# Graph network on one core: a relational ring of sixteen pairs of gathered tiles, and the tile's number in the job word

**Profile.** The page is one execution under the profiler, slowest core; times in us unless marked ns, Lnnn a source line. Parts: engine busy times, 40 slices in busy tenths (PEclk is TensorE's granted clock), DMA queues, the critical chain, the costliest instruction groups (busy, mean ns, idle before and its releaser), DMA issues.

```text
span 4976.1 us, 117082 instructions
## 1 busy us (share of the span) xinstructions
PE 3461.7 (70%) x28494; PEld 2512.7 (50%) x28494; DVE 2886.1 (58%) x10496; ACT 1578.3 (32%) x4098; POOL 2663.3 (54%) x2838
## 2 busy tenths in 40 slices
PE   3555446666766776666664788876888777887886
PEld 2322234444444454444443666665666665666665
DVE  6555554555555665555556666665666565666666
ACT  1000004555555245555552222222222222222221
POOL 4666635555555345555554555554555554555553
PEclk7666668999899899999996888888888897888888
DMA  2111146666667356666663333333333332333332
GB/s 56 43 35 38 38 142 171 171 172 175 172 173 174 88 160 174 173 174 174 173 172 103 98 101 97 98 97 91 99 95 96 95 97 77 91 91 91 94 90 83
DMA packets 386474, 576.30 MB, mean 116 GB/s; under 512 B 134783, under 2 KB 272434, under 8 KB 386164
## 3 DMA queue, kind: packets, MB, share of 16 engines
q0 software_dynamic: 155264, 442.19, 31.9%
q1 hardware_dynamic: 176106, 123.75, 8.6%
q10 hardware_dynamic: 54794, 6.81, 0.9%
HBM read 531.36 MB, written 41.07 MB: 115 GB/s over the span
## 4 chain that ended last, share of the span: by engine, by line
issue 22%; PE 20%; DVE 18%; DVEq 13%; another core or an unknown queue 8%; ACT 2%; POOL 1%; DMA 0%; ACTq 0%; POOLq 0%
PE bank L1308 10%; DVE ht L1956 4%; PE bank L1295 4%; DVE rings L2014 3%; DVE region L2021 3%; DVEq L2021 2%; DVEq L2014 2%; DVEq L804 2%; PE bank L1237 2%; DVE region L1966 2%; PE bank L1283 2%; DVE ht L1943 2%; DVEq L788 1%; DVEq L222 1%
## 5 line engine op out<-in xcount | busy, mean ns | idle before, releaser
L690 POOL DMA_INDIRECT gring<-h_rows,gidx x1248 | 1194.6, 957 | 951.2 <-issue 455.2
L1308 PE MATMUL bank<-rings 128*128 128x96 f32 x6192 | 978.0, 311 | 438.9 <-DVE rings L2082 163.5
L1308 PEld LDWEIGHTS bank<-rings 128*128 128x128 f32 x6192 | 876.7, 218 | 651.3 <-issue 323.0
L1391 ACT ACTIVATE rings<-rings 128x512 f32<-128x512 f32 x774 | 487.5, 630 | 1679.7 <-DVE rings L2014 1034.8
L2014 DVE TENSOR_TENSOR rings<-bank,gring 128x256 f32<-128x256 f32 x1548 | 652.8, 422 | 547.7 <-issue 369.8
L656 POOL DMA_INDIRECT gring<-kv_rows,gidx x512 | 485.0, 947 | 468.4 <-PE bank L1225 253.8
L2021 DVE TENSOR_TENSOR region<-region,bank 128x192 f32 x1548 | 545.8, 353 | 317.7 <-issue 126.7
L1956 DVE CUSTOM_DVE_ANT_0 ht<-bank,rings,ht 128x128 f32<-128x128 f32 x1024 | 357.7, 349 | 621.1 <-remote 433.1
L656 POOL DMA_INDIRECT ht<-kv_rows,gidx x512 | 485.1, 947 | 387.1 <-PE bank L1225 210.8
L1432 ACT ACTIVATE ht<-ht,ntop 128x129 f32<-128x129 f32 x1024 | 413.7, 404 | 702.4 <-DVE ntop L1956 553.5
L631 POOL DMA_INDIRECT edge_records<-rings x416 | 409.9, 985 | 262.7 <-issue 153.8
(11 more groups left out here) (320 smaller groups left out, 4399.0 us busy)
## 6 DMA issues: line engine op xcount, KB each, us to landing
rings<-node_in_window_T SPq DMA_DIRECT2D x256, 128.0 KB
rings<-edge_attr_T SPq DMA_DIRECT2D x1548, 16.0 KB
gring<-h_rows,gidx POOLq DMA_INDIRECT x1248
kv_rows<-rows SPq DMA_DIRECT2D x50, 258.0 KB
ht<-h_rows SPq DMA_DIRECT2D x75, 128.0 KB
gring<-kv_rows,gidx POOLq DMA_INDIRECT x512
ht<-kv_rows,gidx POOLq DMA_INDIRECT x512
region<-edge_records SPq DMA_DIRECT2D x13, 576.0 KB, 6.9
```

Source lines behind the costliest of these rows:

```text
L690: g.indirect_dma_start(out=gring_r[:, 2 * u + k, :], out_offset=None, in_=h_d[l], in_offset=bass.IndirectOffsetOnAxis(ap=gidx_r[:, half, 2 ...
L1308: ins = pe.matmul(b[:, (2 * k + c) * SEG:(2 * k + c + 1) * SEG], prod[:, slot % RL, (2 * k + c) * P:(2 * k + c + 1) * P], one, start=True, ...
L1391: act.activation(prod[:, slot % RL, :], prod[:, slot % RL, :], ACT.Relu).then_inc(s_msg, 1)
```

**Old kernel.**

| what | value |
|---|---|
| time, median of 3 runs | 4980.41 us (4954.72 to 4988.93) |
| profiled execution | 4978.05 us, span 4976.1 us |
| mean granted TensorE clock | 0.851 |
| busy over the span: TensorE, VectorE, GpSimd, ScalarE | 3461.7, 2886.1, 2663.3, 1578.3 us |
| first and last start of a relational gather | 2703.4 and 4925.4 us |
| one relational gather on GpSimd, median | 946 ns |

**Reference program.**

```python
def _rgcn_layer(x, src, dst, edge_type, edge_attr, W, root, bias, nn_w, nn_b):
    n = x.shape[0]
    edge_w = edge_attr @ nn_w.T + nn_b          # 32 attributes -> 256 weights per edge
    msg = jax.nn.relu(x[src] * edge_w)
    out = x @ root + bias
    for r in range(3):
        mask = edge_type == r
        m = jnp.where(mask[:, None], msg, 0.0)
        s = jax.ops.segment_sum(m, dst, num_segments=n)
        cnt = jax.ops.segment_sum(mask.astype(x.dtype), dst, num_segments=n)
        out = out + (s / jnp.maximum(cnt, 1.0)[:, None]) @ W[r]
    return out

x = _layernorm(x + attention_layers(x, edge_index, ...))
h = x
for l in range(3):
    h = _rgcn_layer(h, src, dst, edge_type_3, edge_attr_32, W[l], root[l], bias[l], nn_w, nn_b)
x = _layernorm(x + h)
```

**Patch.** The ring of gathered rows has 32 tiles instead of 16. Its tensor is laid in one piece with the space of the turned features (`ht`), which are no longer needed when the relational layers begin, so that the second half of the ring lies in the beginning of that space; the root rows, the statistics of the last norm and the row buffer move behind it. The two halves of the gather loop write the two halves of the ring. The first two rounds of gathers wait for no slot, and the table of freed slots is built for sixteen pairs. In the job word the first tile's place takes five bits, and the second tile's whole number takes nine: its low five bits are the place, and half the number plus one, added by a register operation, is the count of landed pairs. The operations that built the landed field of the table go.

```diff
--- before.py
+++ after.py
@@ -56,8 +56,10 @@
 HALVES = -(-RPAIRS // (U // 2))
 JOBC = HALVES * HALF
 HREC = HALF // 2
-WBITS, PBITS, LANDBITS = 7, 4, 8
-PLACE_AT, LAND_AT = 2 * WBITS, 2 * WBITS + 2 * PBITS
+RING = 2 * TU
+WBITS, PBITS, TBITS = 7, RING.bit_length() - 1, 9
+PLACE_AT, TILE_AT = 2 * WBITS, 2 * WBITS + PBITS
+RINGPAIRS = RING // 2
 LASTWIN = NWP - 1
 GT = CT // TU
 GPAIRS = CT // 2
@@ -98,6 +100,7 @@
 EPS = 1e-5
 SCALE = HD ** -0.5
 MASKED, RESTART, KEEP = 1e30, 1e29, -1e30
+assert CT <= 1 << TBITS and TILE_AT + TBITS < 32 and GT % 2 == 0
 assert CT % UC == 0 and CT % TU == 0 and GT % 2 == 0 and CT <= PITCH and N <= PACK and NP * PACK < 1 << 24
 assert NGRP % 2 == 0 and UC == 2 * TU and NT % HG == 0 and NT % DG == 0 and (NT - 1) % OG == 0 and RPAIRS <= FREEMASK and GPAIRS <= LANDMASK
 assert (CG + 1) * NW <= 512 and EW == EJ - 1 and 0 < ELAST < EP and G % GU == 0 and T == TRIPS * TU and G == GTRIPS * GU and NWP > NW and T % P == 0
@@ -291,8 +294,10 @@
         nnwt = sb("nnwt", [P, D], F32)
 
 
-        ht_flat = sb("ht", [P, 2 * NP], F32)
-        ht = ht_flat[:, :].rearrange("p (c n) -> p c n", c=2)
+        KVRING = TU // 2 * KVW
+        rows_ht = sb("rows_ht", [P, KVRING + 2 * NP], F32)
+        ht_flat = rows_ht[:, KVRING:KVRING + 2 * NP]
+        ht = ht_flat.rearrange("p (c n) -> p c n", c=2)
         REGION = 2 * NP + NWP * P + NWP * VW
         region = sb("region", [P, REGION], F32)
         at = 0
@@ -307,8 +312,9 @@
         racc = region[:, 0:2 * NREL * NP].rearrange("p (s n) -> p s n", n=NP)
         assert 2 * NREL * NP <= at and CB * UC * REC <= NWP * VW and NT * D <= NWP * VW
 
-        rootrow = ht_flat[:, 0:D]
-        ln2_at = [D]
+        behind_ring = RING * D - KVRING
+        rootrow = ht_flat[:, behind_ring:behind_ring + D]
+        ln2_at = [behind_ring + D]
 
         def ln2_space(k):
             space = ht_flat[:, ln2_at[0]:ln2_at[0] + NT * k]
@@ -318,9 +324,10 @@
         ln2_mv, ln2_sd = ln2_space(2), ln2_space(2)
         hrow = ht_flat[:, ln2_at[0] + 8:ln2_at[0] + 8 + D]
         st_cur, mv_cur = ht_flat[:, ln2_at[0]:ln2_at[0] + 6], ht_flat[:, ln2_at[0] + 6:ln2_at[0] + 8]
-        gring = sb("gring", [P, TU // 2, KVW], F32)
+        assert ln2_at[0] + 8 + D <= 2 * NP
+        gring = rows_ht[:, 0:KVRING].rearrange("p (u k) -> p u k", k=KVW)
         gring_ht = ht_flat[:, 0:TU // 2 * KVW].rearrange("p (u k) -> p u k", k=KVW)
-        gring_r = gring[:, :, :].rearrange("p u k -> p (u k)")[:, 0:TU * D].rearrange("p (u f) -> p u f", f=D)
+        gring_r = rows_ht[:, 0:RING * D].rearrange("p (u f) -> p u f", f=D)
 
         def kv_slot(i):
 
@@ -396,7 +403,7 @@
         pos_lo = sb("pos_lo", [EP, CG], I32)
         pos_hi = sb("pos_hi", [EP, CG], I32)
 
-        gring_flat = gring[:, :, :].rearrange("p u k -> p (u k)")
+        gring_flat = rows_ht[:, 0:KVRING]
         blank = gring_flat[:, 0:REC]
         blank_lin = gring_flat[0:1, REC:REC + P]
         iota_t = gring_flat[0:NWP, 512:512 + JOBC]
@@ -414,12 +421,12 @@
         ended_j = made(NWP, JOBC // 2, BF16)
         ended_f = made(NWP, GPAIRS // 2, BF16)
         winj_f, tilej_f, free_f = made(1, JOBC), made(1, JOBC), made(1, GPAIRS)
-        lands, winj_i, tilej_i = made(1, JOBC // 2, I32), winj_f.bitcast(I32), tilej_f.bitcast(I32)
+        winj_i, tilej_i = winj_f.bitcast(I32), tilej_f.bitcast(I32)
         assert table_at[0] <= TU // 2 * KVW
 
         attrs = ht_flat[:, 0:CB * UC * ND].rearrange("p (s m) -> p s m", s=CB)
         behind = TU // 2 * KVW
-        eat_out = gring[:, :, :].rearrange("p u k -> p (u k)")[:, 0:EO * 4 * P].rearrange("p (s m) -> p s m", s=EO)
+        eat_out = rows_ht[:, 0:KVRING][:, 0:EO * 4 * P].rearrange("p (s m) -> p s m", s=EO)
         et = ht_flat[:, behind:behind + 2 * RL * (P + 1)].rearrange("p (s e) -> p s e", e=P + 1)
         assert CB * UC * ND <= behind
         behind += 2 * RL * (P + 1)
@@ -671,13 +678,13 @@
                     g.sem_inc(s_land)
 
                 def step(trip, u, half):
-                    first = isinstance(trip, int) and trip == 0
+                    first = isinstance(trip, int) and trip < RINGPAIRS // U
                     last = isinstance(trip, int) and trip == GT - 1
                     if u == 0:
                         g.wait_ge(s_gi, l * GT + trip + 1)
                         if not first:
                             g.reg_load(free_regs, free_t[:, bass.ds(trip * U, U)])
-                    if not (first and u < LAND):
+                    if not (isinstance(trip, int) and trip == 0 and u < LAND):
                         landed(0, (u - LAND) % U, trip if u >= LAND else trip - 1)
                     if u == U // 2 and not last:
                         copy_indices(1 - half, trip + 1)
@@ -688,7 +695,7 @@
                     g.sem_inc(s_gate)
                     for k in range(2):
                         g.indirect_dma_start(
-                            out=gring_r[:, 2 * u + k, :], out_offset=None, in_=h_d[l],
+                            out=gring_r[:, half * TU + 2 * u + k, :], out_offset=None, in_=h_d[l],
                             in_offset=bass.IndirectOffsetOnAxis(ap=gidx_r[:, half, 2 * u + k:2 * u + k + 1], axis=0))\
                             .then_inc(s_g[u], 16)
 
@@ -808,10 +815,10 @@
                                           skip_runtime_bounds_check_because="the tables hold places of node groups only")
 
             def place(p, k):
-                return field(p, PLACE_AT + k * PBITS, PBITS)
+                return field(p, TILE_AT if k else PLACE_AT, PBITS)
 
             def landed(p):
-                return field(p, LAND_AT, LANDBITS)
+                return field(p, TILE_AT + 1, TBITS - 1) + 1
 
             return load, window, place, landed
 
@@ -1778,8 +1785,8 @@
             step(v.tensor_scalar(next_b[:, :], ones_b[0:NWP, :], next_c, None, ALU.mult))
             step(v.tensor_scalar(place_r, iota_t[:, 0:NWP], place_c, None, ALU.is_equal))
             step(v.tensor_scalar(ended, iota_t[:, 0:T], tend_c, None, ALU.is_ge))
-            step(v.tensor_scalar(ended_f[:, 0:U], iota_t[:, 0:U], fl_c, None, ALU.is_ge))
-            step(v.tensor_scalar(ended_f[:, U:GPAIRS], iota_t[:, 1:2 * (GPAIRS - U):2], fl_c, None, ALU.is_ge))
+            step(v.tensor_scalar(ended_f[:, 0:RINGPAIRS], iota_t[:, 0:RINGPAIRS], fl_c, None, ALU.is_ge))
+            step(v.tensor_scalar(ended_f[:, RINGPAIRS:GPAIRS], iota_t[:, 1:2 * (GPAIRS - RINGPAIRS):2], fl_c, None, ALU.is_ge))
             after()
             tell("ended", v.tensor_scalar(ended_j, iota_t, je_c, None, ALU.is_ge))
             v.wait_ge(event("tile_w"), 1)
@@ -1787,9 +1794,9 @@
             step(v.tensor_copy(cnt_p, bank[1][0:SEG, 0:NWP]))
             step(v.tensor_copy(winj_f[:, 0:512], bank[4][0:1, 0:512]))
             step(v.tensor_copy(winj_f[:, 512:JOBC], bank[5][0:1, 0:JOBC - 512]))
-            step(v.memset(free_f[:, 0:U], 1.0))
-            step(v.scalar_tensor_tensor(free_f[:, U:GPAIRS], iota_t[0:1, 1:2 * (GPAIRS - U):2], 2.0,
-                                        bank[5][0:1, 128 + U:128 + GPAIRS], ALU.add, ALU.add))
+            step(v.memset(free_f[:, 0:RINGPAIRS], 1.0))
+            step(v.scalar_tensor_tensor(free_f[:, RINGPAIRS:GPAIRS], iota_t[0:1, 1:2 * (GPAIRS - RINGPAIRS):2], 2.0,
+                                        bank[5][0:1, 128 + RINGPAIRS:128 + GPAIRS], ALU.add, ALU.add))
             step(v.tensor_scalar(wt_c[:, :], bank[6][:, 257:256 + 2 * T // P:2], first_c[:, 0:1], float(-W), ALU.add, ALU.mult))
             step(v.tensor_tensor(start_f[:, :], start_f[:, :], bank[6][:, 256:256 + 2 * T // P:2], ALU.subtract))
             step(v.tensor_scalar(tab_win[:, 0:512], bank[2][0:1, 0:512], first_c[0:1, 0:1], None, ALU.add))
@@ -1811,19 +1818,14 @@
             wins = tilej_i.rearrange("o (p k) -> o p k", k=2)
             pairs = tab_tile.rearrange("o (p k) -> o p k", k=2)
             firsts, seconds = winj_i[:, 0:JOBC // 2], winj_i[:, JOBC // 2:JOBC]
-            step(v.tensor_scalar(lands, pairs[:, :, 1], 1, None, ALU.logical_shift_right))
-            step(v.tensor_scalar(firsts, pairs[:, :, 0], TU - 1, PLACE_AT, ALU.bitwise_and, ALU.logical_shift_left))
-            step(v.tensor_scalar(seconds, pairs[:, :, 1], TU - 1, PLACE_AT + PBITS, ALU.bitwise_and, ALU.logical_shift_left))
+            step(v.tensor_scalar(firsts, pairs[:, :, 0], RING - 1, PLACE_AT, ALU.bitwise_and, ALU.logical_shift_left))
+            step(v.tensor_scalar(seconds, pairs[:, :, 1], TILE_AT, None, ALU.logical_shift_left))
             step(v.tensor_scalar(tab_job, wins[:, :, 1], WBITS, None, ALU.logical_shift_left))
             after()
-            step(v.tensor_scalar(lands, lands, 1, None, ALU.add))
             step(v.tensor_tensor(firsts, firsts, seconds, ALU.bitwise_or))
             step(v.tensor_tensor(tab_job, tab_job, wins[:, :, 0], ALU.bitwise_or))
             after()
```

(5 more changed lines are left out.)

**Predicted.** TensorE was taken to set the relational stage's pace, with gathers waiting for the consumers. From 4980.41 us, minus 10 for shorter waits, plus 10 for register additions, minus 1 for table operations, it forecast 4980 us, 4940 to 5020 in 8 of 10.

**Effect.** New time over old: 1.0095, so slower.

The changed kernel takes 5033.11 us (median of 10 runs, 5015.98 to 5043.77), the kernel before, run beside it, 4989.12 us (10 runs, 4954.72 to 5000.09). The ratio is 1.0095, with a 95% interval of 1.0071 to 1.0118. The profiled execution has a span of 5035.3 us; TensorE's granted clock is 0.845 (0.851 before), and its busy time is the same (3457.1 us, before 3461.7).

A forecast was written before the change was run, and what follows sets the result against it.

The forecast's parts named there:

- its idle time moves and the consumers' work stays: Relational stage: more slots let GpSimd, idle 951.2 us before its gathers, run eight pairs further ahead; consumers' work is unchanged.
- The gain from deeper slots: Relational stage: VectorE's 25.5 us of waits for GpSimd's landing signal shrink, winning some 5 to 15 us.
- The added register operation: VectorE's sequencer: one addition per landing number, 774 pairs at about 0.05 us, 39 us, up to 12 us on the path.
- table operations: Job table: three small operations go, saving about 1 us.
- the prediction's own third: VectorE's sequencer: about a third of the 39 us of added register operations lies on the path, as with line 804.
- The forecast's strongest other way out: VectorE's 369.8 us of issue waits before products partly hide late landing signals; a seventh gone gives about 4925 us.

The follow-up runs named there:

- paced start: Changed kernel with eight pairs of lookahead, plus waits holding each layer's fourth to eighth pair of gathers until earlier pairs are summed: 4992.10 us, 1.0017 of the kernel before.

**Why the prediction was wrong.**

The prediction was 4980 us (4940 to 5020), no change; measured were 5033.11 us against 4989.12 us, 0.95% slower.

**The main cause.** At the start of each relational layer all slots of the ring are free. With the ring of eight pairs GpSimd issued 16 gathers back to back, some 20 us; with sixteen pairs it issues 32 and then two more, some 43 us. During such a run TensorE's completions, the semaphore updates that tell VectorE of finished sums, come up to some 38 us after the matmuls (in the second layer the matmuls of the first two pairs' sums stand at 3481.55 to 3483.77, their semaphore's updates at 3502.12 and 3521.06). So VectorE, and through it ScalarE and TensorE, stand still for most of the run: in the three layers the first sums were told 29 to 37 us after the first gather and the second ones at 48 us, some 5 us behind the run's end, where the kernel before had both at 23 us. VectorE's product for the 17th of a layer's 258 pairs of jobs moved from 60 to 63 us after the layer's first gather to 84 us, 68 us in three layers. With all of the change but only eight pairs of lookahead the kernel took 4995.38 us, 1.0012 of the kernel before (0.9992 to 1.0031): the loss is gone. With the sixteen pairs and a 0.6 us memset behind each pair of gathers it took 4991.06 us (1.0011); there the loss at the starts fell from 68 to 21 us, though GpSimd could run as far ahead and moved the rows nearly as fast. The two share only that the long run of gathers is broken.

**The step that failed: "its idle time moves and the consumers' work stays".** The prediction's sum had no term for GpSimd's running further ahead, because GpSimd was idle 951.2 us and off the path. The work did stay (TensorE was busy 3457.1 us after, 3461.7 before), but its timing did not: what GpSimd did while not idle, and when, set the start of each layer, which got 21.5 to 23.7 us longer. The kernel before already hinted at this: in the second layer's start, from 3452 to 3462 us, GpSimd was busy 7.70 us of 10 and VectorE 0.42 us. An estimate from that trace alone, sixteen more gathers at 0.95 us and a gap of 0.30 us, would have been 16 x 1.25 = 20 us a layer.

**The gain from deeper slots: right in direction, wrong in place.** Some 5 to 15 us were expected from shorter waits for GpSimd's signal that a pair has landed. Those waits went from 25.5 to 19.9 us. The larger gain was elsewhere: GpSimd, eight pairs further ahead, is done sooner at the end of a layer, and the last 17 pairs of jobs took 5.4 + 9.7 + 7.0 = 22 us less in three layers. It hid a third of the loss: 68 - 22 = 46 us, and the middles of the layers add 5 us, 51 us in the two profiled executions against 44 us between the medians.

**The added register operation: counted three times.** It was priced at up to 12 us for 774 pairs of jobs. The traces have 258 more of these register operations after than before, 257 of them in the first relational layer, of 0.04 us in the median; the two later layers have as many as they had. So it is one layer's 258 pairs, and by the prediction's own third some 3 us, an estimate from those counts. (Four table operations went, not three.) The times cannot tell so small a cost: with the operation kept and the lookahead taken back the time was the old one within -0.1 to +0.3%, and 0.3% is 15 us.

**The forecast's strongest other way out**, that the landing signal hides in VectorE's 369.8 us of waits under "issue" and that a seventh of it would go, did not happen: these waits are 370.7 us after.

**The bytes were not the cause.** With the gathers of the first sixteen pairs cut to half rows the start still took 83 to 84 us. The Trainium skill's "DMA: Bandwidth & Descriptors", section "Anatomy of one DMA — SWDGE (gpsimd) path", gives a fixed part of about 2 us per transfer beside a part that grows with the bytes; half rows should thus change a gather little, an estimate from that page. The trace agrees as far as it goes: the gathers of half rows took GpSimd 946 ns in the median, the same ones with whole rows 949 ns; from a gather's start on GpSimd to its landing it took some 2.2 us against 2.5 us; and the stall stayed.

**What stays open** is why completions are late. The runs show that it takes an unbroken run of gathers, and that neither their bytes nor a busy GpSimd alone does it. Whether the matmuls themselves run late or only their semaphores arrive late cannot be told, since the profile models their ends. The Trainium skill's "SBUF — State Buffer", section "Who interferes with whom", says that a DMA never contends with a compute engine. The measurement differs as far as TensorE's completions go: they were 0.01 us late in the median with no gather running and 11.85 us in runs of nine and more. By which path the gathers hold them up, and whether the ports of that section have a part in it, no run here shows.

**What to carry to other kernels.**

A deeper buffer changes how long the filling engine may run without a break, and the filling happens when all slots are free, at the start of a stage: look there first, stretch by stretch, and not at averages over the stage. On this kernel a long unbroken run of gathers from GpSimd held up the engines that they feed; where that shows, limit the lookahead or break the run before making the ring deeper. That took the loss away here but brought no gain: the kernels with eight pairs of lookahead, with a paced start and with pauses took 4991 to 4995 us, the kernel before beside them 4985.82 us. One that holds back only the first run of a layer and keeps sixteen pairs of lookahead behind it was not run. A wait booked as "remote" on one core is worth opening: it can be an own engine's semaphore that came too late to be matched.

**What the runs showed that was not expected.**

- TensorE's completions get later as the unbroken run of gathers gets longer: 0.01 us in the median up to two gathers, 1.48 us at three to four, 11.85 us at nine and more (kernel before, relational stage; only six updates in the last group).
- The stall moves with the run. With waits between a layer's first gathers the first sums were told 9.3 us after the first gather (22.9 us without them), and the consumers stopped later, when GpSimd ran freely again; the total stayed 4992.10 us.
- A memset of 128x600 (0.61 us) behind each pair of gathers is enough to let most completions through: behind the first 10 us of the second layer GpSimd is busy 8.3 to 8.6 us in 10 and TensorE 6.0 to 8.0, where without the memset it was 0 to 2 us. They still come up to 7.5 us late.
- TensorE's clock falls with the stall: the rows of the changed kernel in which TensorE does next to nothing (0 to 2 us in 10) stand at a granted 0.50 but for the first (0.79), the lower level (1.2 GHz), and after the stall the clock rises again (0.83 in the first 10 us after it).
